# Layer 0's post-processing ends one group later, layer 1 begins on twelve key tiles of two heads

## The chip, the cores and the metric

The kernel runs on the 8 cores of one Trainium2 chip. Every core computes one of the 8 batch entries; the cores share nothing but the masks and weights that each loads for itself. The metric is the device time of the slowest core in microseconds, the median of several runs. TensorE is PE here, VectorE is DVE, ScalarE is ACT, GpSimd is POOL and SyncE is SP.

## What is computed

Two layers over 2048 nodes with 256 features and 4 heads of 64 features. Layer 0 is attention in which the 2048 keys are cut into 8 chunks of 256, each with its own softmax; the chunks' contexts are added. Then come the output projection, the residual, a layer norm with gamma and beta, another residual and a layer norm. Layer 1 is graph attention whose score is a sum of a term of the query and a term of the key.

```python
q, k, v = x @ Wq.T + bq, x @ Wk.T + bk, x @ Wv.T + bv          # 4 heads
scores = clip(einsum(q, k by chunks of 256) / 8, -10, 10)
scores = where(mask == 0, -10, scores)
attn = softmax(scores, within the chunk)
out = einsum(attn, v) @ Wo.T + bo + x
x1 = layernorm(x + layernorm(out) * gamma + beta)
# layer 1
Wh = (x1 @ W) by heads
e = a_src . Wh[i] + a_dst . Wh[j];  e = where(e > 0, e, 0.2 * e)
alpha = softmax(where(adj != 0, e, -inf), over j)
return layernorm(x1 + elu(alpha @ Wh))
```

## The kernel before

**Layer 0.** The queries are taken in NG = 4 groups of 512. A group has 8 chunks x 4 heads = 32 units (u = 0 to 31 in a group, k = 0 to 127 over all). A unit has two PE parts: its scores (four 512-column matmuls, line 770) and, four units later, its context (32 short matmuls, line 789). In between DVE clips and masks (line 1289), ACT takes the exponential (918) and POOL subtracts what the high half of a probability holds (531), or DVE in one unit of eight (1297, `low_by_vector`). ACT scales a context by its denominator (960) and DVE adds it up (1314). All engines run their own instructions in the order in which the program issues them.

**Jobs on PE beside the units.** `side_jobs()` writes out by hand at which unit a job of another stage is issued between scores and context, and over how many units it is spread: the projections Q, K, V; T1 (transposes of a group's context), Wo (output projection, two halves), T2 (transposes of x1), AB (the node scores of layer 1), AT (their rows), Wh (x1 @ W, two halves) and the maxima of the key terms. Two PSUM banks serve all jobs in turn. The elementwise part of a group's post-processing is spread over units by `post` on DVE and on ACT and by conditions on POOL: residual and statistics, spread (`bn_aggr`, line 1187), norm factors on POOL, first normalisation on ACT, gamma and residual on POOL (`norm_out`), second statistics, second factors, second normalisation on ACT (933). In the kernel before the second half of this for group g - 1 lies near the end of group g, and T2, AB and AT of a group are issued two groups later, those of the last two groups after layer 0.

**Layer 1.** Nine passes, each a head and 1024 queries (the last two 512), over 16 key tiles of 128. `SEQ` lists the 144 pairs (pass, key tile) in order, m counts them. For a tile ACT makes a step buffer (`step`, 1014: relu of query term + key term, by which DVE sees where the sum is positive), DVE masks it with the adjacency (`mask1`, 1344) and, for a narrow tile, makes a second operand (1348). PE then adds the tile's products to PSUM (`sums1`, 837 and 842): a wide tile has 130 and 65 columns, a narrow one 65 and 65. No engine runs more than four tiles ahead of PE. The value operands are pieces of w: `products` (Wh times two exponentials of the key term, POOL 619 or DVE 1325), `w_high` (a bf16 copy on ACT, 1002) and `products_low` (the rest, POOL 626 or DVE 1332). At the end of a pass DVE scales its sums (`scale1`, 1363 to 1376).

**The beginning of layer 1.** The exponentials need the maximum of all key terms, which the last group supplies late. So passes 0 and 1 begin on the first 8 key tiles (`PT`) with exponentials relative to the maximum of these ("early max"), in two pieces of w, and `fit` on ACT (1043) multiplies their sums in PSUM to the final maximum before key tile 8. The same two pieces are later made again with the final exponentials for passes 2 and 3. `w_high`s have places in the list of steps:

```python
SEQ = ([(p, jt) for p in range(EARLY) for jt in range(PT)] + [(p, jt) for p in range(EARLY) for jt in range(PT, NT)] +
       [(p, jt) for p in range(EARLY, len(PASSES)) for jt in range(NT)])
BY_VECTOR = (2, 3)
W_HIGH_AT = {19 + 8 * i: 4 + i for i in range(len(W_PIECES) - 4)}
```

The last group's normalisation runs on DVE in `post_last` beside the first six masks.

## Time and profile before

| | us |
|---|---|
| three timed runs, median | 604.67 |
| lowest and highest | 602.88, 607.15 |
| the profiled execution | 604.96 |
| its slowest core (core 0), first to last instruction | 603.2 |
| its fastest core | 592.2 |
| busy on core 0: PE, DVE, ACT, POOL | 512.3, 494.5, 465.6, 328.3 |

All rows are of core 0 of the profiled execution; times count from its first instruction. Layer 0's units run from about 21 us to 371 us, layer 1's first matmul is at 380 us, its last at 592 us. "Busy" is the time in which an engine works; a matmul's record overlaps the next one's by some 0.1 us, so tile times are read from start to start. PEclk is the clock that TensorE was granted, as a share of 2.4 GHz; it knows two levels, 2.4 and 1.2 GHz, so 0.90 means a fifth of the time at the lower one.

### The profile page before, as it was taken

How to read it: one execution, taken by the hardware profiler on the slowest of the kernel's cores; microseconds unless marked ns; L12 is line 12 of the kernel's file. 1: busy time of each engine (PE TensorE's matmuls, PEld its weight loads, DVE VectorE, ACT ScalarE, POOL GpSimd, SP SyncE). 2: the span in 40 equal slices, each digit the busy share in tenths (PEclk: the TensorE clock that was granted, in tenths of full speed). 3: DMA queues.
4: the chain of work that ended last, by engine and by line, in shares of the span. 5: the costliest groups of instructions: out<-in, count | busy, mean ns of one | idle time of the engine just before them, and what ended most of it. 6: DMA issues, size and time to landing. Idle time of an engine off the chain costs nothing.

```text
span 603.2 us, 21538 instructions; the slowest of 8 cores (592.2 to 603.2 us)
## 1 busy us (share of the span) xinstructions
PE 512.3 (85%) x9166; PEld 423.8 (70%) x9166; DVE 494.5 (82%) x888; ACT 465.6 (77%) x923; POOL 328.3 (54%) x226
## 2 busy tenths in 40 slices
PE   3799799889887899988998886889678879999992
PEld 2577577667565567656776655779678878999992
DVE  1478779788989988899889895646999999999974
ACT  1388767789788997979987987466976857988694
POOL 0176545676898978898968987520543540000102
PEclk9899989999999999999999989979978988999997
DMA  8533826232123322133412003010110141101013
GB/s 191 138 90 95 134 64 193 47 102 67 46 76 93 107 72 72 37 95 84 142 37 69 5 2 75 33 37 3 37 37 2 39 141 38 38 11 30 4 39 104
DMA packets 32191, 41.13 MB, mean 68 GB/s; under 512 B 2592, under 2 KB 20704, under 8 KB 32096
## 3 DMA queue, kind: packets, MB, share of 16 engines
q1 hardware_dynamic: 31120, 38.97, 23.8%
q8 instruction: 72, 1.18, 0.8%
q10 hardware_dynamic: 976, 0.79, 0.6%
q14 instruction: 23, 0.19, 0.1%
HBM read 29.23 MB, written 4.23 MB: 55 GB/s over the span
## 4 chain that ended last, share of the span: by engine, by line
PE 38%; DVE 23%; ACT 17%; issue 11%; DMA 6%; SPq 2%; POOL 2%; DVEq 0%; ACTq 0%; POOLq 0%
PE ps L837 11%; PE ps L789 7%; DVE room L1289 7%; PE ps L842 6%; PE ps L770 6%; ACT room L918 5%; DVE room L1344 5%; DMA room<-room 4%; ACT ps L960 4%; PE ps L713 3%; ACT room L1014 3%; PE ps L671 3%; DVE room L1314 2%; DVE edge L1119 2%; SPq L413 1%
## 5 line engine op out<-in xcount | busy, mean ns | idle before, releaser
L531 POOL TENSOR_TENSOR room<-room 128x1024 f16<-128x1024 f32 x112 | 217.5, 1951 | 96.0 <-ACT room L918 89.7
L837 PE MATMUL ps<-room 128*128 128x130 bf16 (+3 forms) x2048 | 173.3, 216 | 22.1 <-DVE room L1344 12.4
L918 ACT ACTIVATE room<-room,consts 128x1024 f32<-128x1024 f32 x128 | 148.9, 1163 | 48.2 <-DVE room L1289 46.9
L789 PEld LDWEIGHTS ps<-room 128*128 128x128 bf16 (+1 forms) x4096 | 138.8, 99 | 60.2 <-issue 41.9
L1289 DVE SCALAR_TENSOR_TENSOR room<-ps,clip_hi 128x1024 f32<-128x1024 f32 x128 | 155.0, 1211 | 20.5 <-PE ps L770 19.4
L789 PE MATMUL ps<-room 128*128 128x65 bf16 (+1 forms) x4096 | 145.6, 194 | 30.7 <-DVE room L1314 25.8
L1014 ACT ACTIVATE room<-adj_in,b_step 128x1024 bf16<-128x1024 f32 (+1 forms) x144 | 141.6, 1043 | 31.3 <-DVE room L1344 28.9
L837 PEld LDWEIGHTS ps<-room 128*128 128x128 bf16 x2048 | 133.7, 100 | 24.9 <-DVE room L1344 15.6
L770 PE MATMUL ps<-room 128*128 128x512 f16 x512 | 133.8, 384 | 9.8 <-DMA room<-room 9.8
L842 PE MATMUL ps<-room,edge 128*128 128x65 bf16 x1376 | 129.2, 197 | 0.0
L1344 DVE TENSOR_TENSOR room<-room,edge 128x1024 bf16<-128x1024 bf16 (+1 forms) x144 | 102.8, 747 | 12.6 <-ACT room L1014 8.7
L842 PEld LDWEIGHTS ps<-room,edge 128*128 128x128 bf16 x1376 | 110.5, 101 | 0.4 <-issue 0.4
L960 ACT ACTIVATE ps<-ps,rden 128x64 f32<-128x64 f32 x448 | 101.2, 299 | 5.9 <-DVE rden L1304 5.4
L770 PEld LDWEIGHTS ps<-room 128*128 128x128 f16 x512 | 42.1, 99 | 42.3 <-DMA room<-room 7.2
L1314 DVE TENSOR_TENSOR room<-ps,room 128x256 f32<-128x256 f32 x112 | 46.6, 416 | 15.8 <-ACT ps L960 15.3
L573 POOL TENSOR_SCALAR var<-mv 128x4 f32<-128x4 f32 (+1 forms) x11 | 2.8, 252 | 97.2 <-DVE mv L1187 96.6
L842 PE MATMUL ps<-room 128*128 128x65 bf16 (+1 forms) x672 | 47.3, 197 | 0.0
L671 PE MATMUL ps<-xt_wh,w_t 128*128 128x256 f32 x128 | 36.1, 405 | 9.9 <-DMA xt_wh<-xT 8.2
L1119 DVE TENSOR_SCALAR edge<-adj_in 128x1024 bf16<-128x1024 int32 x32 | 32.6, 1020 | 12.4 <-DMA adj_in<-adjT 12.4
L842 PEld LDWEIGHTS ps<-room 128*128 128x128 bf16 x672 | 42.5, 99 | 0.0
L671 PEld LDWEIGHTS ps<-xt_wh,w_t 128*128 128x128 f32 x128 | 25.8, 204 | 18.0 <-issue 9.0
L1348 DVE TENSOR_TENSOR room<-room,edge 128x1024 bf16<-128x1024 bf16 x42 | 34.8, 828 | 1.4
(124 smaller groups left out, 504.5 us busy)
## 6 DMA issues: line engine op xcount, KB each, us to landing
adj_in<-adjT SPq DMA_DIRECT2D x32, 512.0 KB, 4.1
...
```

The lines of the kernel that those rows point to most:

```text
L531: nc.gpsimd.tensor_tensor(probs_lo[:, k % LOWS, :, :], probs[:, k % PROBS, :, :], probs_hi[:, k % PROBS, :, :], ALU.subtract).then_inc(s_l ...
L671: last = nc.tensor.matmul(o[:, cols], w_t[:, "QK".index(kind), f, p * P:p * P + P], x_t[:, g, f, cols], start=(f == 0), stop=(f == FT - 1))
L770: last = nc.tensor.matmul(ps[:, 2 * (k % 2) + j, :], k16[:, c, h, j * P:j * P + P], q16[:, g % 2, part, h, :], start=(part == 0), stop=(pa ...
L789: last = nc.tensor.matmul(ps[:, 4 + k % 2, t * DV:t * DV + width], p[:, slot, j, t * P:t * P + P], v[:, c, h, j, :], start=(j == 0 and t = ...
L837: last = nc.tensor.matmul(o[:, 0:DX if both else DV], g_bufs[:, m % 4, tok], w[:, h, jt, 0:DX if both else DV], start=first, stop=False, s ...
L842: last = nc.tensor.matmul(o[:, DV:DX], rest, w[:, h, jt, DV:DX], start=False, stop=False, skip_group_check=True)
L918: nc.scalar.activation(probs[:, k % PROBS, :, :], probs[:, k % PROBS, :, :], ACT.Exp, scale=0.125, bias=consts[:, 0:1]).then_inc(s_e0, 1)
L960: last = nc.scalar.activation(o if c else ctx0[:, g % 2, t, h * D:h * D + D], o, ACT.Copy, scale=rden[:, k % 4, t:t + 1])
L1014: nc.scalar.activation(step_bufs[:, m % 4, 0:n * P], a_bc[:, i % 2, at:at + n * P], ACT.Relu, scale=STEP, bias=b_step[:, h, jt:jt + 1]).th ...
L1289: nc.vector.scalar_tensor_tensor(out=probs[:, k % PROBS, :, :], in0=ps[:, 2 * (k % 2):2 * (k % 2) + 2, :], scalar=-CLIP, in1=clip_hi[:, (g ...
L1314: nc.vector.tensor_tensor(acc, o, acc, ALU.add).then_inc(s_add, 1)
L1344: nc.vector.tensor_tensor(g_bufs[:, m % 4, 0:n * P], step_bufs[:, m % 4, 0:n * P], there, ALU.logical_and).then_inc(s_g, 1)
```

## The change

- The post-processing of a group g - 1 now ends within group g: Wo is one unit per half (u = 9, 10), residuals, statistics, factors and normalisations move to units 10 to 24, T2 comes at 26 and 27, AB at 29 and 30 of the same group; AT and Wh of group g - 2 move to 2 and 12 to 17. POOL's bias additions move to 26 and 28 for every group.
- The tail of layer 0: unit 125's low part is made by DVE (its last one, 127, still is). The early maximum covers 12 key tiles (`KNOWN`) and its jobs and AT of group 2 stand between the last contexts. T1 of the last group is copied by ACT instead of DVE.
- SP stores x1 of a group in the next group's last chunk and loads the first two rows of query terms (`load_a`) right after the masks are made.
- Layer 1: passes 0 and 1 run over 12 key tiles before anything of the last group is needed. Passes 2 and 3 (the same heads) use the same pieces and are fitted too, so four passes are fitted and no piece is made twice. `PIECES` has six of eight key tiles and four of four. The order of tiles interleaves passes 2, 3 and 4 around the fits. DVE makes the products of the first piece; POOL makes the rest in order.
- Key tiles 5 and 7 of passes 0 and 1 (and 9 and 11 as before) are narrow: wide tiles are 0 to 3 and the even ones.
- The step has no factor of 2^30 any more, so `b_step` goes.
- In `post_last` the masks of eleven tiles stand between the steps of the last normalisation.

```diff
 def low_by_vector(k):
-    return k % LOW_EVERY == LOW_EVERY - 1 or k == UNITS - 1
+    return k % LOW_EVERY == LOW_EVERY - 1 or k == UNITS - 3
 
...
 def wide(p, jt):
 
+    if p < EARLY and jt < KNOWN:
+        return jt < GT or jt % 2 == 0
     if p < H:
-        return jt % 2 == 0 or p < EARLY and jt < PT
+        return jt % 2 == 0
...
     for g in range(1, NG):
-        at = [(("T1", g - 1, 0), 6, 1), (("T1", g - 1, 1), 7, 1), (("Wo", g - 1, 0), 9, 2), (("Wo", g - 1, 1), 11, 2)]
+        at = [(("T1", g - 1, 0), 6, 1), (("T1", g - 1, 1), 7, 1), (("Wo", g - 1, 0), 9, 1), (("Wo", g - 1, 1), 10, 1),
+              (("T2", g - 1, 0), 26, 1), (("T2", g - 1, 1), 27, 1), (("AB", g - 1, 0), 29, 2)]
         if g >= 2:
-            at += [(("T2", g - 2, 0), 4, 1), (("T2", g - 2, 1), 5, 1), (("AB", g - 2, 0), 13, 2),
-                   (("AT", g - 2, 0), 16, 1)]
+            at += [(("AT", g - 2, 0), 2, 1), (("Wh", g - 2, 0), 12, 3), (("Wh", g - 2, 1), 15, 3)]
         if g + 1 < NG:
             at += [(("Q", g + 1, 0), 18, 4), (("Q", g + 1, 1), 22, 4)]
-        if g >= 2:
-            first, n = (26, 2) if g + 1 < NG else (18, 4)
-            at += [(("Wh", g - 2, 0), first, n), (("Wh", g - 2, 1), first + n, n)]
-        if g + 1 == NG:
-            at += [(("early max", 0, 0), 27, 1), (("early max", 1, 0), 31, 1)]
         jobs += [(job, PER_G * g + u, n) for job, u, n in sorted(at, key=lambda a: a[1])]
     return jobs
...
+LAST_JOBS = [("early max", 0, 0), ("early max", 1, 0), ("AT", NG - 2, 0), ("T1", NG - 1, 0), ("T1", NG - 1, 1),
+             ("Wo", NG - 1, 0), ("Wo", NG - 1, 1), ("Wh", NG - 2, 0), ("Wh", NG - 2, 1), ("T2", NG - 1, 0),
+             ("T2", NG - 1, 1), ("AB", NG - 1, 0), ("max", 0, 0), ("max", 1, 0), ("Wh", NG - 1, 0), ("Wh", NG - 1, 1),
+             ("AT", NG - 1, 0)]
...
+SEQ = (tiles_of(0, range(KNOWN)) + tiles_of(1, range(KNOWN)) +
+       tiles_of(0, range(KNOWN, NT)) + tiles_of(1, range(KNOWN, NT)) +
+       tiles_of(2, range(KNOWN)) + tiles_of(3, range(GT)) + tiles_of(2, range(KNOWN, NT)) +
+       tiles_of(3, range(GT, KNOWN)) + tiles_of(4, range(GT)) + tiles_of(3, range(KNOWN, NT)) +
+       tiles_of(4, range(GT, NT)) + [(p, jt) for p in range(5, len(PASSES)) for jt in range(NT)])
...
+PIECES = [(0, 0, PT), (0, PT, GT), (1, 0, PT), (1, PT, GT), (0, KNOWN, GT), (1, KNOWN, GT),
+          (2, 0, PT), (2, PT, PT), (3, 0, PT), (3, PT, PT)]
+BY_VECTOR = (0,)
+EARLY_PIECES = 4
+W_HIGH_AT = {7: 1, 9: 2, 13: 3, 18: 4, 19: 5, 29: 6, 37: 7, 45: 8, 53: 9}
+FIT_AT = {20: 0, 27: 1, 47: 2, 63: 3}
...
                 if 1 <= g < NG - 1 and c >= 6:
                     stack_q(g + 1, c - 6)
                 if g >= 2 and c == 0:
-                    store_x1(g - 2)
-                if g >= 2 and c == 1:
                     load_x(g)
-                if g >= 2 and c == 5:
+                if g >= 2 and c == 3:
                     store_a(g - 2)
+                if g >= 1 and c == 7:
+                    store_x1(g - 1)
...
-            store_x1(NG - 2)
-            sp.wait_ge(s_edge, STEPS)
             sp.wait_ge(s_as, DMA * 2)
             for i in range(EARLY):
+                sp.wait_ge(s_edge, STEPS - 1 + i)
                 load_a(i)
             store_a(NG - 2)
...
                 if not low_by_vector(k):
                     low0(k)
-                if u in (30, 31) and g < NG - 1:
-                    add_biases(g, u - 30)
-                if g >= 1 and u in (15, 27):
-                    if u == 15 and g >= 2:
+                if u in (26, 28):
+                    add_biases(g, u // 2 - 13)
+                if g >= 1 and u in (12, 21):
+                    if u == 12 and g >= 2:
                         pool.wait_ge(s_x1, g - 1)
-                    norm_factors(GT, s_lnf if u == 15 else s_ln2)
-                if g >= 1 and u in (13, 16):
-                    add_beta(g - 1, u // 3 - 4)
-                if g >= 1 and u in (20, 21, 22, 23):
-                    norm_out(g - 1, u // 2 - 10, u % 2)
-                if g >= 2 and u == (30 if g + 1 < NG else 22):
+                    norm_factors(GT, s_lnf if u == 12 else s_ln2)
+                if g >= 1 and u in (13, 14):
+                    add_beta(g - 1, u - 13)
+                if g >= 1 and u in (15, 16, 17, 18):
+                    norm_out(g - 1, (u - 15) // 2, (u - 15) % 2)
+                if g >= 2 and u == 19:
                     ones_of_wh(g - 2)
...
+            products_low(0)
             for i in range(2):
-                add_biases(NG - 1, i)
...
+                add_beta(NG - 1, i)
+            pool.wait_ge(s_x1, NG - 1)
+            norm_factors(GT, s_lnf)
+            ones_of_wh(NG - 2)
+            whole(1)
+            products(2)
+            norm_factors(GT, s_ln2)
+            products_low(2)
+            whole(3)
+            ones_of_wh(NG - 1)
+            for r in range(EARLY_PIECES, len(PIECES)):
+                whole(r)
...
             for k in range(UNITS - CTX_LAG, UNITS):
                 context0(k)
+                if k < UNITS - 1:
+                    side(LAST_JOBS[k - UNITS + CTX_LAG])
...
+                h, made = PASSES[p][0], narrow_before(m)
+                both = wide(p, jt)
                 r = piece(p, jt)
...
+                if r is not None:
                     pe.wait_ge(s_wh, r + 1)
                     pe.wait_ge(s_wlo, r + 1)
...
-                if jt == PT and p < EARLY:
+                if jt == KNOWN and p < FITTED:
                     pe.wait_ge(s_fit, p + 1)
...
+            for f in range(FT):
+                side(("T1", NG - 1, f))
+            for i in range(2):
+                side(("Wo", NG - 1, i))
+            sums(0, 2)
+            side(("Wh", NG - 2, 0))
+            sums(2, 3)
+            side(("Wh", NG - 2, 1))
+            sums(3, 10)
+            for f in range(FT):
+                side(("T2", NG - 1, f))
+            sums(10, 12)
+            side(("AB", NG - 1, 0))
+            sums(12, 13)
...
+            side(("Wh", NG - 1, 0))
+            sums(14, 15)
+            side(("Wh", NG - 1, 1))
+            sums(15, 18)
             side(("AT", NG - 1, 0))
-            for m in range(EARLY * PT, len(SEQ)):
-                sums1(m)
+            sums(18, len(SEQ))
...
-                if u in (19, 20):
-                    i = u - 19
+                if u in (14, 15):
+                    i = u - 14
...
-                if u in (31, 32):
-                    i = u - 31
+                if u in (23, 24):
+                    i = u - 23
...
                         nc.scalar.activation(exps[:, :, :], gat_nd0[:, :, :], ACT.Exp, scale=by,
                                              bias=consts[:, 1:2]).then_inc(s_xy0, 1)
-            for job in DRAIN_JOBS:
-                side(job)
+                    side(("AT", NG - 2, 0))
+            for f in range(FT):
+                side(("T1", NG - 1, f))
...
+                nc.scalar.activation(step_bufs[:, m % 4, 0:n * P], a_bc[:, i % 2, at:at + n * P], ACT.Relu,
+                                     bias=ab[:, 1, h, jt:jt + 1]).then_inc(s_st, 1)
...
-                act.wait_ge(s_o1, (p + 1) * PT)
+                act.wait_ge(s_o1, M_AT[p, KNOWN - 1] + 1)
...
+                    o = ps[:, 3 * (p % 2) + k0:3 * (p % 2) + k1, 0:ns * DX].rearrange("p k (s d) -> p k s d", d=DX)
...
+            side_after = {3: [("Wh", NG - 2, 0)], 4: [("Wh", NG - 2, 1)], 11: [("T2", NG - 1, 0), ("T2", NG - 1, 1)],
+                          16: [("Wh", NG - 1, 0)], 17: [("Wh", NG - 1, 1)], 21: [("AT", NG - 1, 0)]}
...
+            for m in range(len(SEQ)):
                 p, jt = SEQ[m]
                 step(m)
-                if m == 21:
-                    side(("AT", NG - 1, 0))
-                if m == 18:
-                    fit(1)
+                if m == 15:
+                    exponentials()
+                for job in side_after.get(m, ()):
+                    side(job)
                 if m in W_HIGH_AT:
                     w_high(W_HIGH_AT[m])
+                if m in FIT_AT:
+                    fit(FIT_AT[m])
...
-                if u in (11, 13) and j == 2:
-                    resid(("Wo", g, u // 2 - 5))
-                if u in (12, 14) and j == 2:
-                    i = u // 2 - 6
+                if u in (10, 11) and j == 2:
+                    resid(("Wo", g, u - 10))
+                if u in (11, 12) and j == 2:
+                    i = u - 11
                     dve.wait_ge(s_rs, 2 * g + i + 1)
                     statistics(z, (2 * i, 2 * i + 1), 2 * i)
-                if u in (25, 26) and j == 2:
-                    i = u - 25
+                if u in (19, 21) and j == 2:
+                    i = u // 2 - 9
                     dve.wait_ge(s_z, 2 * g + i + 1)
                     statistics(z, (2 * i, 2 * i + 1), 2 * i)
-                if u in (15, 27) and j == 0:
+                if u in (12, 21) and j == 2:
                     spread(GT)
-                if u == PER_G + 14 and j == 2:
+                if u == PER_G - 1 and j == 2:
                     copy_ab(("AB", g, 0))
-                if g == NG - 3 and j == 2 and u in (PER_G + 16, PER_G + 28):
-                    greatest(u == PER_G + 28, "early max", s_ge, slice(0, PT))
+                    if g == NG - 2:
+                        greatest(0, "early max", s_ge, slice(0, KNOWN))
...
                 for i in range(2):
-                    mask1(i)
                     resid(("Wo", g, i))
                     dve.wait_ge(s_rs, 2 * g + i + 1)
                     statistics(z, (2 * i, 2 * i + 1), 2 * i)
-                for m in range(2, 4):
-                    mask1(m)
+                    mask1(i)
                 dve.wait_ge(s_x1, g)
                 spread(GT)
+                masks(2, 3)
...
-                copy_ab(("AB", NG - 2, 0))
+                masks(3, 6)
...
+                    masks(6 + i, 7 + i)
                 settled()
                 statistics(z, range(GT))
                 spread(GT)
-                for m in range(4, 6):
-                    mask1(m)
+                masks(8, 11)
...
                 if k == UNITS + 1:
+                    greatest(1, "early max", s_ge, slice(0, KNOWN))
+                if k == UNITS + 2:
                     o = filled(("early max", 1, 0))
                     nc.vector.tensor_copy(gat_b0[:, :], o[:, 0:H]).then_inc(s_ge, 1)
                     dve.wait_ge(s_ge, 4)
...
+                    nc.vector.tensor_tensor(gat_nd0[:, :, :], gat_b0[:, :].unsqueeze(2).to_broadcast([P, H, KNOWN]),
+                                            ab[:, 1, :, 0:KNOWN], ALU.subtract).then_inc(s_ge, 1)
+
+            dve.wait_ge(s_xy0, 2)
+            nc.vector.tensor_scalar(gat_y0[:, :, :], gat_y0[:, :, :], -1.0, None, ALU.mult).then_inc(s_y0, 1)
+            dve.wait_ge(s_wh1, NG - 2)
+            dve.wait_ge(s_whc, 2 * (NG - 2))
+            dve.wait_ge(s_y0, 1)
+            products(0)
             post_last()
...
+            masks(11, 13)
             copy_ab(("AB", NG - 1, 0))
             greatest(0, "max", s_gv, slice(0, NT))
...
+            masks(13, 14)
             greatest(1, "max", s_gv, slice(0, NT))
...
+            masks(14, 15)
             o = filled(("max", 1, 0))
...
+            masks(15, 16)
             dve.wait_ge(s_xy, 3)
-            did(nc.vector.tensor_scalar(gat_y[:, :, :], gat_y[:, :, :], -1.0, None, ALU.mult))
+            nc.vector.tensor_scalar(gat_y[:, :, :], gat_y[:, :, :], -1.0, None, ALU.mult).then_inc(s_gy, 1)
```

## Rows read from the trace of the kernel before

**Rows 1.** windows of core 0: busy us (count) by engine, PEclk, DMA

```profile
380.00:424.00 44.00, 38.97 (x590) 36.74 (x591) 27.99 (x69) 25.95 (x37) 12.22 (x16) 0.92 0.05 15
424.00:506.30 82.30, 65.84 (x1537) 64.71 (x1538) 77.74 (x96) 62.97 (x63) 35.00 (x19) 0.90 0.18 54
506.30:567.00 60.70, 59.80 (x1540) 59.31 (x1537) 58.61 (x114) 51.63 (x54) 0.55 (x2) 1.00 0.07 21
117.10:198.60 81.50, 69.08 (x1193) 49.13 (x1194) 72.55 (x127) 69.54 (x171) 66.55 (x43) 1.00 0.28 77
198.60:281.30 82.70, 74.29 (x1237) 55.13 (x1234) 74.59 (x132) 73.23 (x182) 71.94 (x45) 1.00 0.28 79
```

**Rows 2.** PE in order of time, tile starts: start us, us, engine, line

```profile
523.19 0.23 PE L837 MATMUL ps<-room 128*128 128x65 bf16 x2
...
524.15 0.28 PE L837 MATMUL ps<-room 128*128 128x130 bf16 x2
...
525.54 0.22 PE L837 MATMUL ps<-room 128*128 128x65 bf16 x2
```

**Rows 3.** windows of line 837 alone on PE

```profile
424.00:506.30 82.30, 65.17 (x769) 0.90 0.18 54
```

**Rows 4.** PE in order of time, jobs of the last groups after layer 0

```profile
387.77 1.93 PE L726 MATMUL ps<-wa,xt_wh 128*128 128x8 f32 x16
389.55 3.70 PE L713 MATMUL ps<-w,xt_wh 128*128 128x256 f32 x16
...
397.94 1.07 PE L701 MATMUL ps<-ident,xk 128*128 128x128 f32 x8 [0.41 <-DVE xk L1265]
```

**Rows 5.** windows of line 1344 (masks) on DVE

```profile
424.00:506.30 82.30, 48.92 (x50) 0.90 0.18 54
```

**Rows 6.** windows of line 1348 (narrow tiles) on DVE

```profile
424.00:506.30 82.30, 23.00 (x25) 0.90 0.18 54
```

**Rows 7.** DVE in order of time: start us, us, line, operation, count

```profile
385.44 0.37 DVE L1187 BATCH_NORM_AGGREGATE mv<-stats 128x2 f32<-128x6 f32 x4
...
396.42 1.38 DVE L1265 TENSOR_SCALAR xk<-room,mv,rstd 128x256 f32<-128x256 f32 x4 [1.47 <-POOL shift L578]
...
423.02 0.69 DVE L1344 TENSOR_TENSOR room<-room,edge 128x1024 bf16<-128x1024 bf16 x1
...
438.17 3.27 DVE L1344 TENSOR_TENSOR room<-room,edge 128x1024 bf16<-128x1024 bf16 x2
```

**Rows 8.** POOL in order of time

```profile
366.04 3.48 POOL L537 TENSOR_TENSOR xk<-xk,bias_all 128x512 f32<-128x512 f32 x2
...
430.88 1.50 POOL L619 TENSOR_TENSOR room<-xt_wh,gat_x 128x520 f32<-128x520 f32 x1
...
438.25 2.63 POOL L626 TENSOR_TENSOR room<-room 128x1040 f16<-128x1040 f32 x1 [4.42 <-ACT room L1002]
```

**Rows 9.** PE in order of time, scores of two units of group 2

```profile
229.16 1.03 PE L770 MATMUL ps<-room 128*128 128x512 f16 x4
...
231.86 1.02 PE L770 MATMUL ps<-room 128*128 128x512 f16 x4
```

**Rows 10.** chain that ended last, between layers: start us, us, what

```profile
369.75 1.01 ACT xk L933 x2
...
371.24 6.77 DMA adj_in<-a_scratch
...
378.04 1.16 ACT room L1014
```

**Rows 11.** line 1297 on DVE: ns min/median/max, first and last start us

```profile
L1297 DVE TENSOR_TENSOR room<-room x16: 1210/1216/2261, 45.2 to 366.1; 128x1024 f16<-128x1024 f32 x16
```

**Rows 12.** ACT in order of time: a fit, a w_high, four steps

```profile
418.13 1.54 ACT L1043 ACTIVATE ps<-ps,gat_fit 128x390 f32<-128x390 f32 x4
...
427.33 1.07 ACT L1002 ACTIVATE room<-xk 128x1040 bf16<-128x1040 f32 x1
...
430.53 4.25 ACT L1014 ACTIVATE room<-adj_in,b_step 128x1024 bf16<-128x1024 f32 x4
```

229 lines of the change are left out of this document (62 added, 167 removed).

## The prediction

> **What bounds the kernel now.** The windows view comes first [rows 1]. In two groups of layer 0 (117.1 to 198.6 and to 281.3 us) PE is busy 69.08 of 81.50 and 74.29 of 82.70 us, DVE 72.55 and 74.59: two engines near 90%, neither with room to catch up. From 506.3 to 567 us PE works 59.80 of 60.70 us, so there nothing but PE matters. Between lies the stage that this change redraws. From 424 to 506.3 us PE is busy 65.84 of 82.30 us, DVE 77.74, or 94%: DVE sets the pace.
>
> What a tile costs PE alone is read where it never waits [rows 2]: a narrow key tile runs from 523.19 to 524.15 (0.96 us), a wide one from 524.15 to 525.54 (1.39 us). Line 837 issues 16 matmuls for a full tile, so its 769 in the window from 424 us [rows 3] are 48 tiles, by the code half wide and half narrow. They need 24 x 1.39 + 24 x 0.96 = 56.4 us and take 82.3: **25.9 us are lost there.** The 16 wide tiles before, from 380 us, need 22.2 us and the jobs of the last two groups about 13.5 [rows 4], which is 1.93 and 3.70 for group 2; 1.07, again about 1.9 and 3.7, and about 1 for maximum and rows, for group 3, of 44.00: 8 us lost.
>
> Why DVE is full after 424 us shows in its masks: 50 instructions of line 1344 take 48.92 us [rows 5], 25 of line 1348 23.00 [rows 6]. Undisturbed, one takes 0.69 [rows 7], the one at 423.02, so 75 need 51.7 of the 71.9 us: **20.2 us are blocking**. One case: two masks begin at 438.17 and take 3.27 us [rows 7], while POOL's 2.63 us subtraction runs from 438.25 to 440.88 [rows 8]; the second ends only after it.
> The Trainium skill states this as a rule ("SBUF — State Buffer", section "Who interferes with whom"): a VectorE instruction with two SBUF inputs and a GpSimd instruction that reads SBUF exclude each other, whichever starts first, for its whole length. The trace agrees (3.27 us against 2.63).
>
> **The change, part by part.** The sum is made against the profiled execution: 604.96 us, of which core 0's span is 603.2; the median of the three timed runs, 604.67, lies 0.3 below.
>
> *Layer 0, groups.* Post-processing of a group now ends in the next group. Per group the jobs stay the same in number, except that group 1 gains T2 and the node scores: 1.07 + 1.93 = 3.0 us of PE [rows 4]. Price: group 2 already carries T2, scores and Wh (6.7 us of PE) more than group 1 and lasts only 1.2 us longer [rows 1], 0.18 us per us. So +0.5; at worst all 3.0, at best 0.
> The two Wo halves are now one unit each, not two. A unit with four such matmuls lasts 231.86 - 229.16 = 2.70 us [rows 9]; one matmul is 3.70 / 16 = 0.23 [rows 4], so a unit without any lasts 1.78 on PE and one with eight 3.62. PE's total is unchanged (10.8 us for four units), but DVE needs 74.59 / 32 = 2.33 per unit [rows 1], so the two emptied units cannot run at 1.78: 1.1 per group, 3.3 in all if nothing is caught up. On the other side statistics and spread leave the full units 25 to 27. I take +1.5, between -2 and +4. POOL's steps are packed into units 12 to 18, so its subtractions fall behind; it was busy 71.94 of 82.70 us [rows 1], which leaves 0.3 us per unit to recover. Contexts run four units after their scores, which hides it; without that cover DVE would wait for the residual sums at unit 21, a us or so per group, inside the 4.
> *Queues.* SP stores group 2's rows within group 3 and then loads the first two source rows, each behind the masks that free its buffer. Today the chain goes from ACT's second normalisation of group 2 through that load, 6.77 us, to the first step [rows 10]. It leaves the chain. What is late next: the last addition, then T1, its copies (now ACT's, ahead of the first w_high) and Wo's 3.70 us, ahead of tile 0 in PE's queue as before. They end when the load did, so its 6.77 us buy nothing by themselves. The first mask now stands behind residual and statistics: +0.3 us, between -1 and +1.5. T2 of group 2 leaves this gap too, but no PE work is in the chain there [rows 10], so it buys nothing.
> *The tail of layer 0.* Unit 125's subtraction moves from POOL to DVE, in front of the last clip. Such a one takes 1.216 us as a rule and 2.261 at most [rows 11], that one beside POOL's bias additions, 3.48 us for two [rows 8]; these are now earlier, so I take 1.2. The early maximum sits between the last contexts (+0.9, as PE waits for DVE there), and one pair of ACT's second normalisations, 1.01 us [rows 10], leaves (-1.0). Sum +1.1, between 0 and +3.
>
> *Layer 1, PE.* The node scores of group 2, 1.93 us, leave the stretch after 380 us (Wh stays). Four tiles of passes 0 and 1 turn from wide to narrow: 4 x (1.39 - 0.96) = 1.7. Together **-3.6 us**; PE is the filled engine there (38.97 of 44.00 us), so this counts. At worst 1.7 of it goes again, as the four tiles cost DVE 4 x 0.69; DVE has that room before 424 us (27.99 of 44.00).
> *Layer 1, remaking.* Ten pieces of eight key tiles become six of eight and four of four. After 424 us POOL has four full pieces and two halves instead of six full ones: a full one is about 1.5 + 1.5 + 2.6 us [rows 8], so one piece, 5.6 of the 35.00 us that POOL was busy [rows 1], goes. Blocking in proportion: 20.2 x 5.6 / 35.0 = -3.2; the half-length instructions outlast a mask by little, so I take **-3.8**, between 0 (the same blocks come beside other masks) and -6.
> *Clock.* The mean granted clock is 0.90 of 2.4 GHz in that stretch [rows 1], so 8.2 us of full clock are lost at the lower level of 1.2, with PE waiting on DVE ahead of it. I take one fifth back: -1.7, between +2 and -5.
> *Two more fits*, 1.54 us each on ACT [rows 12], in front of steps. ACT has 48 steps of 1.06 us, four fits, and w_high copies of up to 1.07 [rows 12], some 63 us, in a stretch of 78; four tiles of the next pass cover each fit on PE. But ACT also waits in its queue for pieces 4 and 5, which POOL can make only after Wh of group 3, with steps 19 and 20 behind it, masks and PE behind those. +1.0, between 0 and +4.
> *The chain of the last normalisation.* Eleven masks stand in it, and POOL's pieces 1 to 3 run beside it. Its first spread starts at 385.44 and the x1 at 396.42 [rows 7]. Seven more masks are about 5 us; PE has four more tiles ahead of T2, about 4.7. Taken as 0, between -1 and the third rival.
>
> Sum: +0.5 + 1.5 + 0.3 + 1.1 - 3.6 - 3.8 - 1.7 + 1.0 = -4.7, so 604.96 - 4.7 = **600.3 us**.
>
> **The rivals.** *First: the losses collapse.* If DVE gets room, PE no longer waits at each scaling of a pass, the clock stays up, and half of the 25.9 us comes back, 13 instead of 3.8 + 1.7 - 1.0 = 4.5: 591.8 us. For it: after 506.3 us, where POOL is idle, the clock is 1.00 and PE hardly waits [rows 1]. Against it: the lookahead stays four tiles, and ACT's 63 us is a floor above PE's 56.4.
> *Second, slower: lumps in layer 0.* A Wo unit of 3.62 us leaves DVE without scores for 3.62 - 2.33 = 1.3 us; with both engines near 90% none of it is caught up: 2.6 us per group, 7.8 instead of 1.5, and group 1's jobs cost 3.0 instead of 0.5. That is +8.8: 609.1 us. It ends above the time of before as soon as some half of this is exposed. For it: the shares in rows 1. Against it: the 0.18 us per us that group 2 shows.
> *Third: masks in the chain.* If POOL's pieces 1 to 3, 16 key tiles or 11.2 us, block the chain one for one, x1 comes 11.2 + 5 us later against 4.7 of cover; PE, which has 5 us of slack there already counted as lost, idles about 6 us more and falls to half clock once, 1.7: 608 us.
> The Trainium skill's rule above (same page and section) says so most plainly: by it a mask that meets such an instruction waits for all of it, which speaks against masks in a chain beside POOL's products.
> That the change doesn't do what it says is no case of its own: the instructions that go are gone from the code.
>
> **How the numbers follow.** Forecast 0.45, first rival 0.25, second 0.17, third 0.13. About 1% (598.6 and 610.7 around the median) is what a measurement of this kernel tells from no change. Below it lie the first rival and the lower flank of the forecast, 0.25 + 0.13; above it the far halves of the second and third, 0.15. The range takes in the first rival's 591.8 and the second's 609.1, with a little for their own bounds: 591 to 611.
>
> **What would show it.** Right: tiles 16 to 64 in 4 to 6 us less, masks with less time over 0.69 apiece, node scores once between tiles 0 and 16, no load of source rows in the chain before the first step, groups of layer 0 within 1 us of today's. Wrong: groups of 84 us or more (second rival); PE idle ahead of the last T2 for over 5 us (third); ACT idle before w_high of piece 4 for several us with PE waiting behind; or tiles 16 to 64 in under 73 us at a clock near 1.00 (first).

## The result, and the profile after

The changed kernel is slower: 623.58 us median of four runs (619.24 to 640.12) against 604.07 of the kernel before on the same chip, a ratio of **1.0295** (95% interval 1.0247 to 1.0343); the ratio leaves out the one disturbed run of 640.12. Forecast was 600.3, at most 611. The profiled execution took 619.24 us; its slowest core is core 4 with 617.4.

The windows of core 4 of the changed kernel, as in [rows 1]: groups 1 to 3 of layer 0, the gap between the layers, tiles 0 to 15, 16 to 63, 64 to 111.

```profile
116.40:203.50 87.10, 74.80 (x1215) 53.90 (x1216) 73.54 (x126) 72.70 (x178) 67.47 (x44) 0.96 0.32 76
203.50:290.10 86.60, 74.87 (x1241) 55.19 (x1238) 74.69 (x132) 73.23 (x183) 69.77 (x46) 1.00 0.32 75
290.10:383.20 93.10, 76.91 (x1354) 56.38 (x1349) 77.60 (x147) 77.01 (x199) 69.36 (x46) 1.00 0.28 57
383.20:393.80 10.60, 7.62 (x24) 6.02 (x25) 4.89 (x10) 7.74 (x15) 3.42 (x2) 0.68 0.00 1
393.80:437.40 43.60, 35.41 (x573) 33.43 (x573) 29.56 (x61) 21.66 (x29) 16.59 (x21) 0.88 0.05 14
437.40:518.10 80.70, 65.44 (x1540) 63.95 (x1538) 67.31 (x93) 62.09 (x72) 28.93 (x19) 0.89 0.24 48
518.10:581.30 63.20, 59.86 (x1543) 59.40 (x1540) 60.06 (x116) 55.05 (x59) 0.88 (x3) 1.00 0.10 28
```

Group 2 carries the same jobs as before with the same busy times on DVE and ACT (74.69 against 74.59, 73.23 against 73.23), and lasts 86.60 us where [rows 1] has 82.70: no work was added there, only waits.

The cores reach group 1 up to 8 us apart, so stages are compared by their median over the eight cores. The table was worked out from the starts of the scores and tiles in each profiled execution. g1 to g3: groups of layer 0 (g3 up to its last context); gap: from that end to key tile 0; T2: from the same end to the last second transposes, so it takes in the gap and the first tiles; then key tiles 0-15, 16-31, 32-63, 64-111; span: the eight cores' median; g3*: the last group on those cores alone whose TensorE clock stays at 2.4 GHz all through it (one to six of the eight, in E11 none).

```
us              g1    g2    g3   gap    T2   0-15 16-31 32-63 64-111  span    g3*
before        82.0  82.8  89.1   8.6  26.4   43.1  29.1  52.7   60.6  597.1   89.1
changed       87.2  86.5  93.8  10.8  38.1   43.4  29.2  49.5   62.1  611.4   93.1
E1 order      87.4  85.6  93.1  10.9  38.0   41.8  29.2  49.9   62.6  611.7   92.3
E2 Wo alone   82.6  83.1  89.4  10.8  28.4   43.9  27.0  53.1   65.0  604.1   89.4
E3 g1, g2     82.7  82.8  94.4  11.2  38.2   41.8  29.2  48.1   62.1  604.7   93.4
E4 Wh early   87.4  86.5  93.1  10.0  33.3   39.6  29.2  48.3   62.9  606.2   93.0
E5 E1+E3+E4   82.2  82.8  92.7  10.0  33.4   39.7  29.2  48.9   62.5  596.9   92.7
E6 relief     85.5  84.5  91.0  10.4  37.4   43.4  29.2  48.4   62.9  606.7   91.0
E7 T2 later   86.3  85.7  93.3  10.6  37.9   43.4  29.2  49.4   61.8  610.3   93.2
E8 masks out  87.9  86.5  96.1  10.0  26.6   39.8  28.4  49.4   62.9  609.4   93.0
E9 E5+relief  82.1  82.8  93.6  10.0  33.4   39.6  29.2  48.2   62.3  600.1   91.4
E10 +bias     82.3  82.8  93.4  10.0  33.4   39.5  29.2  48.5   62.4  596.7   91.8
E11 bias      87.1  86.7  93.8  10.6  37.7   43.4  29.2  49.0   62.1  613.2      -
E12 E5+AB     82.0  82.8  92.0   9.7  33.0   38.8  29.2  49.1   62.1  596.3   92.0
E13 +bias     82.2  82.8  93.6   9.7  33.1   39.7  29.2  49.1   62.4  598.0   92.5
E14 spread    82.7  82.8  94.9   9.7  33.0   39.6  29.2  48.3   62.5  603.4   92.8
E15 E6+E7     84.0  83.6  94.4  10.1  37.1   43.4  29.2  48.4   62.2  605.8   91.2
```

The columns g1 and g3 hold TensorE's clock besides the edits: in these groups it falls to 1.2 GHz for some us on some cores and not on others, in another pattern in every profiled execution. Of the changed kernel, cores 0, 4 and 7 keep 2.4 GHz through the last group and take 93.1 us, so 4.0 of its 4.7 us are there without the clock; of those that lose it, the slowest take 96.1. E4 and E8 issue the same program up to there and differ by 3.0 us in g3 and by nothing in g3*. The windows of the last group on two cores of E9, core 1 and then core 0, show the size of it:

```profile
279.60:371.00 91.40, 79.22 (x1380) 59.28 (x1377) 78.81 (x148) 80.28 (x206) 71.73 (x47) 1.00 0.26 62
277.80:372.30 94.50, 82.24 (x1379) 61.35 (x1376) 78.98 (x148) 80.22 (x205) 71.71 (x47) 0.96 0.24 59
```

**13.6 us were lost in layer 0** (5.2 + 3.7 + 4.7), 2.2 in the gap; layer 1 gains 3.2 at tiles 32 to 63 and gives 1.5 back behind them. Where layer 0 waits, DVE in order of time shows, units 15 to 19 of group 2 (start us, us, [idle before <- who ended it]):

```profile
247.21 2.28 DVE L1285 TENSOR_TENSOR room<-room 128x1024 f16<-128x1024 f32 x1 [0.69 <-ACT room L924]
...
258.53 0.75 DVE L1168 BATCH_NORM_STATS2 stats<-room 128x6 f32<-128x256 f32 x2 [2.46 <-POOL room L568]
```

and POOL beside it:

```profile
246.52 1.89 POOL L536 TENSOR_TENSOR room<-room 128x1024 f16<-128x1024 f32 x1
248.37 2.26 POOL L542 TENSOR_TENSOR xk<-xk,beta_all 128x512 f32<-128x512 f32 x1
250.59 1.27 POOL L563 TENSOR_TENSOR room<-room,gamma_all 128x512 f32<-128x512 f32 x1
251.83 2.34 POOL L536 TENSOR_TENSOR room<-room 128x1024 f16<-128x1024 f32 x1
254.13 1.29 POOL L563 TENSOR_TENSOR room<-room,gamma_all 128x512 f32<-128x512 f32 x1
255.36 1.91 POOL L536 TENSOR_TENSOR room<-room 128x1024 f16<-128x1024 f32 x1
257.21 1.28 POOL L568 TENSOR_TENSOR room<-room,xk 128x512 f32<-128x512 f32 x1
```

POOL never rests here: between its subtraction for one unit (line 536, a split from here on) and the next one stand one or two packed steps, and the statistics, with the next clip behind them, wait 2.46 us for line 568. Unit 15's split on DVE first waits for ACT, which has two pairs of normalisations packed there, and then takes 2.28 us instead of 1.2 [rows 11] beside two of POOL's.

In the gap TensorE tells the story. Changed kernel, core 4; then the kernel before, core 0:

```profile
385.35 1.06 PE L702 MATMUL ps<-ident,room 128*128 128x128 f32 x8 [2.17 <-DVE room L1302]
387.25 6.72 PE L714 MATMUL ps<-w_t 128*128 128x256 f32 x16 [0.83 <-ACT w_t L902]
```

```profile
371.31 1.07 PE L701 MATMUL ps<-ident,xk 128*128 128x128 f32 x8
373.64 1.11 PE L701 MATMUL ps<-ident,room 128*128 128x128 f32 x8 [1.25 <-ACT xt_wh L896]
375.94 3.69 PE L713 MATMUL ps<-w_t 128*128 128x256 f32 x16 [1.19 <-DVE w_t L1464]
```

The second transposes of group 2 (371.31) stood in this gap before. Now PE waits 2.17 us there, and most of the output projection behind it runs at 1.2 GHz: 6.72 us where it took 3.69. On the eight cores it takes 5.1 to 6.7 us. All eight cores of the changed kernel show the lower level within 10 us of layer 0's end; of the kernel before only cores 1 and 6, whose gap is 9.5 us, against 8.2 to 8.8 on the others.

Behind the first tiles ACT loses time on the changed kernel, and DVE's masks behind it:

```profile
387.95 4.25 ACT L1016 ACTIVATE room<-adj_in,ab 128x1024 bf16<-128x1024 f32 x4
400.06 0.60 ACT L907 ACTIVATE xt_wh<-ps 128x512 f32<-128x512 f32 x1 [7.86 <-PE ps L714]
400.55 1.14 ACT L1016 ACTIVATE room<-adj_in,ab 128x1024 bf16<-128x1024 f32 x1
403.25 0.60 ACT L907 ACTIVATE xt_wh<-ps 128x512 f32<-128x512 f32 x1 [1.56 <-PE ps L714]
403.75 3.21 ACT L1016 ACTIVATE room<-adj_in,ab 128x1024 bf16<-128x1024 f32 x3
```

```profile
401.72 0.69 DVE L1321 TENSOR_TENSOR room<-room,edge 128x1024 bf16<-128x1024 bf16 x1 [2.08 <-ACT room L1016]
404.92 0.76 DVE L1321 TENSOR_TENSOR room<-room,edge 128x1024 bf16<-128x1024 bf16 x1 [2.50 <-ACT room L1016]
```

Steps 4 and 5 stand in ACT's queue behind the copies of the third group's projections (Wh), which PE makes behind tiles 1 and 2. ACT idles 7.86 and 1.56 us, and two masks that stand in the chain of the last normalisation wait 4.6.

The masks themselves did get shorter. Windows of line 1321 and 1325 on DVE, which answer to [rows 5] and [rows 6]:

```profile
437.40:518.10 80.70, 42.40 (x48) 0.89 0.24 48
```

```profile
437.40:518.10 80.70, 17.77 (x24) 0.89 0.24 48
```

72 of them take 60.17 us; undisturbed they need 72 x 0.69 = 49.7, so 10.5 us are blocking where there were 20.2. But the 48 tiles, still 24 narrow and 24 wide, take 80.70 us on this core. The waits of the same stretch (in total, times, longest) show what came instead:

```profile
DVE room L1321 <- ACT room L1016: 8.2, 9, 2.2
...
ACT ps L1045 <- PE ps L844: 7.2, 2, 6.9
DVE room L1321 <- PE ps L844: 4.6, 3, 2.5
```

DVE, busy 67.31 us against 77.74, now waits for steps; ACT stands 6.9 us in one of the added fits (line 1045) for the tile that it needs, with steps behind it; and the clock is 0.89, where [rows 1] has 0.90.

### The profile page after: what moved, and what is told of

The parts are those of the page before. It is cut to its first block, busy times and chain, and to the rows that moved or that the text cites. A ratio compares the mean times of both kernels' runs of the same rounds, so it can differ in the third digit from the quotient of the medians.

```text
span 617.4 us, 21555 instructions; the slowest of 8 cores (606.7 to 617.4 us)
## 1 busy us (share of the span) xinstructions
PE 516.4 (84%) x9166; PEld 425.6 (69%) x9166; DVE 489.7 (79%) x886; ACT 466.9 (76%) x933; POOL 319.2 (52%) x228
## 4 chain that ended last, share of the span: by engine, by line
PE 34%; DVE 21%; ACT 20%; issue 14%; POOL 4%; DMA 4%; SPq 2%; DVEq 0%; ACTq 0%; POOLq 0%
PE ps L839 9%; ACT room L924 6%; PE ps L844 6%; PE ps L790 5%; DVE room L1277 5%; ACT ps L966 5%; DVE room L1321 4%; PE ps L771 4%; PE ps L714 4%; ACT room L1016 3%; PE ps L672 3%; DMA room<-room 3%; DVE room L1302 2%; DVE stats L1168 2%; DVE edge L1106 1%
## 5 line engine op out<-in xcount | busy, mean ns | idle before, releaser
L839 PE MATMUL ps<-room 128*128 128x130 bf16 (+3 forms) x2048 | 171.4, 215 | 26.8 <-DVE room L1321 15.4
L790 PE MATMUL ps<-room 128*128 128x65 bf16 (+1 forms) x4096 | 146.1, 195 | 31.7 <-DVE room L1302 29.4
L1016 ACT ACTIVATE room<-adj_in,ab 128x1024 bf16<-128x1024 f32 (+1 forms) x144 | 141.2, 1044 | 17.8 <-DVE room L1321 16.9
L839 PEld LDWEIGHTS ps<-room 128*128 128x128 bf16 x2048 | 133.6, 100 | 30.4 <-issue 18.4
L844 PE MATMUL ps<-room,edge 128*128 128x65 bf16 (+1 forms) x1312 | 122.5, 197 | 0.0
L1321 DVE TENSOR_TENSOR room<-room,edge 128x1024 bf16<-128x1024 bf16 (+1 forms) x144 | 98.7, 714 | 26.2 <-ACT room L1016 18.6
L844 PEld LDWEIGHTS ps<-room,edge 128*128 128x128 bf16 x1312 | 104.6, 100 | 0.0
L844 PE MATMUL ps<-room 128*128 128x65 bf16 x736 | 51.8, 197 | 0.0
L844 PEld LDWEIGHTS ps<-room 128*128 128x128 bf16 x736 | 46.6, 99 | 0.0
L626 POOL TENSOR_TENSOR room<-room 128x1040 f16<-128x1040 f32 (+1 forms) x10 | 18.5, 1849 | 53.1 <-ACT room L1002 53.1
L672 PE MATMUL ps<-xt_wh,w_t 128*128 128x256 f32 x128 | 38.4, 426 | 8.9 <-DMA xt_wh<-xT 8.4
```

What stands on the lines that cost most here:

```text
L672: last = nc.tensor.matmul(o[:, cols], w_t[:, "QK".index(kind), f, p * P:p * P + P], x_t[:, g, f, cols], start=(f == 0), stop=(f == FT - 1))
L790: last = nc.tensor.matmul(ps[:, 4 + k % 2, t * DV:t * DV + width], p[:, slot, j, t * P:t * P + P], v[:, c, h, j, :], start=(j == 0 and t = ...
L839: last = nc.tensor.matmul(o[:, 0:DX if both else DV], g_bufs[:, m % 4, tok], w[:, h, jt, 0:DX if both else DV], start=first, stop=False, s ...
L844: last = nc.tensor.matmul(o[:, DV:DX], rest, w[:, h, jt, DV:DX], start=False, stop=False, skip_group_check=True)
L1016: nc.scalar.activation(step_bufs[:, m % 4, 0:n * P], a_bc[:, i % 2, at:at + n * P], ACT.Relu, bias=ab[:, 1, h, jt:jt + 1]).then_inc(s_st, 1)
L1321: nc.vector.tensor_tensor(g_bufs[:, m % 4, 0:n * P], step_bufs[:, m % 4, 0:n * P], there, ALU.logical_and).then_inc(s_g, 1)
```

## Experiments

**E1 to E4** take one suspect each. E1, one index swapped on GpSimd:

```
-norm_out(g - 1, (u - 15) // 2, (u - 15) % 2)
+norm_out(g - 1, (u - 15) % 2, (u - 15) // 2)
```

> The changed kernel with one thing reordered: GpSimd's four steps of a group at units 15 to 18 run as scale, add, scale, add (half by half) and no longer scale, scale, add, add, so that the first half that VectorE's statistics at unit 19 wait for is ready one unit (2.6 us) earlier. Theory (the packing: VectorE's statistics stand 2.5 us behind GpSimd three times): the wait goes, each of the three groups gains 2 to 2.5 us, 616 to 618 us in all. Rival (the lumps on TensorE are what costs, and the wait only shows where they collect): the units of the statistics get shorter, a later unit gets longer, 622 to 624 us.

Ratio 1.0206 (1.0148 to 1.0264), below the changed kernel's 1.0295, with intervals that overlap. The 2.46 us wait is gone: unit 19 of group 2 lasts 2.78 us and no longer 4.95. But unit 25 grows from 3.26 to 4.32, and group 2 gains 0.9 us, group 3 0.7; in group 1 the median gains nothing, the one core at full clock in both runs 0.9. The wait showed a lag; by itself it was worth less than half of its length.

E2, in the kernel before:

```
-(("Wo", g - 1, 0), 9, 2), (("Wo", g - 1, 1), 11, 2)
+(("Wo", g - 1, 0), 9, 1), (("Wo", g - 1, 1), 10, 1)
```

> The kernel before with one part of the change alone: each half of the output projection in one unit (units 9 and 10) and no longer in two; all that follows stays at its unit. Second rival of the prediction (the lump leaves VectorE without scores, 2.6 us a group): 607 to 612 us, and the groups of layer 0 take 84 to 85 us. Theory (the lump costs 1.7 us at units 9 and 10 and most of it comes back by unit 14; the packing behind it is what costs): 603 to 606.5 us.

Ratio 1.0035 (0.9998 to 1.0072); groups +0.6, +0.3, +0.3. Units 9 and 10 of group 2 cost 1.7 us, of which 0.3 are left at unit 14. The second rival's mechanism is refuted. (The gap of 10.8 in this row is another matter: on four cores the load of the source rows lands late, and ACT's first step waits 5.7 to 6.2 us for it, against 1.9 to 2.7 on the others.)

E3, all steps of groups 1 and 2 at their old units (in short):

```
+if g + 1 == NG: T2 26, 27; AB 29; Wo 9, 10
+else:           T2, AB, AT, Wh of g - 2 and Wo of g - 1 as before
+fast = g == NG - 2      # GpSimd, ScalarE, VectorE likewise
```

> The changed kernel in which only the last group of layer 0 has the packed schedule; in groups 1 and 2 every step of the post-processing, with its transfers, stands at its unit of the kernel before. Theory (the packed schedule costs 6.0, 4.1 and 2.8 us in the three groups, by the pace of the clips; nothing of it comes back later): groups 1 and 2 take 81.5 and 82.7 us again, 612 to 615 us in all. Rival (the loss sits in the end of layer 0 and in layer 1, and the groups' longer times are made up by a shorter wait there): over 620 us.

Ratio 1.0109 (1.0040 to 1.0179); groups 82.7 and 82.8. So the new schedule of groups 1 and 2 costs what the two groups show, 8.2 us, and little of that came back: the last group is 0.6 us longer (0.3 at full clock), the gap 0.4. Here and in what builds on it (E5, E9, E10, E12 to E14) the last group also carries the second transposes and node scores of group 1, as in the kernel before.

E4, third group's projections in the drain, that is, between layer 0's last contexts and key tile 0 (in short):

```
-AT, T1, T1, Wo, Wo, [tiles 0, 1] Wh0 [tile 2] Wh1 [tiles 3 to 9] T2
+AT, Wh0, T1, T1, Wh1, Wo, Wo, [tiles 0 to 9] T2
```

> The changed kernel in which the two projections of the third group's nodes run on TensorE while layer 0 drains (one ahead of the transposes of the last group, one between them and the output projection) and no longer behind key tiles 1 and 2. Theory for layer 1 (the masks that stand in the chain of the last normalisation wait 4.6 us for steps that ScalarE makes late because it waits for those projections; TensorE stands idle and at half clock in the drain meanwhile): tile 0 begins 1 to 2 us later after layer 0's end, the second transposes come 3 to 6 us earlier against it, key tile 32 comes 2 to 5 us earlier, 618.5 to 622 us in all. Rival (the chain itself, with the masks that are in it, sets the time, whatever the order of these projections): key tile 32 as late as now or later, 623 to 626 us.

Ratio 1.0209 (1.0077 to 1.0342), too wide to tell by itself; by stages T2 comes 4.8 us earlier, tile 16 is reached 3.8 us sooner after tile 0, and the gap is shorter, not longer as expected, since PE keeps its clock on all eight cores (here core 1):

```profile
380.56 1.97 PE L714 MATMUL ps<-w,xt_wh 128*128 128x256 f32 x8
382.89 1.06 PE L702 MATMUL ps<-ident,room 128*128 128x128 f32 x8 [0.36 <-DVE room L1302]
384.21 1.99 PE L714 MATMUL ps<-w,xt_wh 128*128 128x256 f32 x8 [0.25 <-ACT w_t L900]
386.04 3.62 PE L714 MATMUL ps<-w_t 128*128 128x256 f32 x16
```

The 3.96 us of work added to the gap are free: 2.4 us of them fill PE's two waits (2.17 and 0.83 us, now 0.36 and 0.25), and the projection behind them takes 3.62 us and not 5.1 to 6.7. Tiles 0 to 15 are rid of that work.

**E5: E1 in the last group, E3 and E4 together.**

> The changed kernel with the three edits of the first runs together: groups 1 and 2 of layer 0 as in the kernel before, GpSimd's steps of the last group half by half, the third group's node projections in the drain. Theory (the costs are separate: groups 1 and 2 cost 8 to 9 us, the late projections 4 to 5 us): what is left is the last group, 4 to 5 us dearer than before, against a layer 1 that is 4 us shorter than before, 603 to 608 us. Rival (the gains of the two runs overlap, since both let the same drain begin with a fuller queue): 609 to 613 us.

Ratio 0.9988 (0.9932 to 1.0044): the time of before again. The gains add up; layer 1 with the gap is 3.8 us shorter than before, the last group 3.6 longer.

**E6 to E8.** E6:

```
-return k % LOW_EVERY == LOW_EVERY - 1 or k == UNITS - 3
+return ... or k >= PER_G and k % PER_G in (13, 17)     # and E1's order
```

> The changed kernel with GpSimd's steps half by half, as in the first run of that kind, and besides two more of a group's 32 splits of probabilities (units 13 and 17) made by VectorE and not by GpSimd, in groups 1 to 3: 3.8 us of GpSimd's work less in the stretch where its nine packed steps stand, 2.4 us of VectorE's more. Theory (GpSimd has more to do between units 12 and 21 than those units last, and hands its lag on whatever the order): each group gains 1.5 to 3 us, 613 to 618 us. Rival (TensorE's lumps and the exchange between engines at units 26 to 30 set the pace, VectorE has nothing to spare): each group loses 1 to 2.5 us, 623 to 628 us.

Ratio 1.0158 (1.0072 to 1.0245); groups 1.7, 2.0 and 2.8 us shorter than the changed kernel's (the last 2.1 at full clock), twice or more what the order alone gave in E1. So GpSimd's queue held up a part of that stretch: 2.0 of the 3.7 us of group 2.

E7 (in short):

```
-T2 26, 27, AB 29 (of g - 1);  AT 2
+T2 0, 1,   AB 4  (of g - 2);  AT 8       # groups 0 and 1 alone
```

> The changed kernel with one part undone: the second transposes and the node scores of the first two groups run at units 0, 1, 4 and 5 of the next group and no longer at 26, 27, 29 and 30 of their own, where each waits for what another engine has just made; all the packing at units 9 to 24 stays. Theory (by the pace of the clips units 27 to 30 cost 3.1 us of the 4.1 of group 2): groups 1 and 2 get 2.5 to 3 us shorter each, groups 2 and 3 get at most 1 us of it back at their beginning, 616 to 619 us. Rival (the packing at units 9 to 24 left a lag that shows at units 27 to 30 whatever runs there): groups as long as now, 621 to 625 us.

Ratio 1.0182 (1.0104 to 1.0260); groups 1 and 2 only 0.9 and 0.8 us shorter. Units 29 and 30 stay long (3.24 and 3.26 us, before 2.70 and 2.06) with no transposes in them.

E8, on E4 (in short):

```
-[tiles 0 to 9] T2 [10, 11] AB [12] max ...   # eleven masks in the chain
+[tiles 0 to 5] T2 [6, 7]   AB [8]  max ...   # six
```

> The kernel with the third group's node projections in the drain, and besides five of the eleven masks (tiles 6 to 10, with two narrow ones, some 4.8 us of VectorE's time) taken out of the chain of the last normalisation and made after it; TensorE runs the second transposes ahead of tile 6 and no longer ahead of tile 10. Theory (third rival of the prediction: every mask in the chain delays the second transposes by its own time, and what follows them is a row of hand-overs that nothing hides): second transposes 4 to 5 us earlier, key tile 32 comes 2 to 4 us earlier, 612 to 616 us. Rival (the tiles that are taken out ahead are missed as filling later on, so that only the order changes): key tile 32 within 1 us of where it is without it, 616 to 620 us.

Ratio 1.0168 (1.0090 to 1.0246). T2 comes 6.7 us earlier than in E4, and key tile 32 only 0.6 us earlier (0 to 31: 68.2 against 68.8). PE's wait ahead of T2 for the x1 grew, on core 1 from 3.3 us (E4, first fence) to 6.8 (E8):

```profile
PE ps L702 <- DVE xk L1251: 3.3, 1, 3.3
```

```profile
PE ps L702 <- DVE xk L1249: 6.8, 1, 6.8
```

Masks taken out of the chain are missed as tiles to fill it. The third rival's price is refuted; nor does its sign show, since PE waits 1.8 to 3.3 us ahead of the last T2 on the changed kernel, not over 5.

**E9 to E11.** E9 is E5 with two more splits on VectorE in the last group; E10 adds the last group's bias additions behind the last split; E11 is the changed kernel with the bias additions alone at their old units (in short).

```
E9  +k in (UNITS - 19, UNITS - 15)
E10 -if u in (26, 28): add_biases(g, ...)      # last group
E10 +for i in range(2): add_biases(NG - 1, i)  # after the loop over units
E11 -if u in (26, 28)
+   +if u in (30, 31) and g < NG - 1           # and as E10 in the last group
```

> The kernel with the three edits together, and in the last group of layer 0 two more splits of probabilities (units 13 and 17) made by VectorE and not by GpSimd. Theory (GpSimd's lag is what the packed last group still pays for): the last group gets 1.5 to 2 us shorter, a ratio of 0.993 to 0.998 to the kernel before. Rival (in the group with no queries to project VectorE is as late as GpSimd): the last group within 0.5 us, a ratio of 0.998 to 1.003.

> The kernel of the run before this one, and besides GpSimd's two additions of the bias in the last group made after its last split, as in the kernel before, and no longer at units 26 and 28. Theory (each addition of 1.3 to 1.7 us delays a split behind it, and slows VectorE's masks and bounds that run beside it, 1.80 us for one that takes 0.39 elsewhere): the last group another 1 to 1.5 us shorter, nothing of it given back since GpSimd stands idle 11.7 us in the drain, a ratio of 0.990 to 0.996. Rival (the additions then delay the products' low part and so key tile 0): the drain longer by what the group gains, a ratio of 0.993 to 0.999.

> The changed kernel with GpSimd's two additions of the bias alone put back to units 30 and 31 (in the last group behind its last split). Theory (units 27 to 31 are long by these additions and not by the second transposes, as the run with those moved let see): groups 1 and 2 0.5 to 1 us shorter, since what units 29 and 30 lose comes back by half at units 0 and 1 of the next group; group 3 1.5 to 2 us shorter; 619.5 to 622 us. Rival (the second transposes' hand-overs are what costs there after all): groups within 0.3 us, 622 to 625 us.

Ratios 0.9987 (0.9951 to 1.0023), 1.0008 (0.9981 to 1.0036) and 1.0281 (1.0192 to 1.0370): three misses of the theory by the time. In E9 the last group is 1.3 us ahead of E5 at unit 28 and 0.9 behind at the end of unit 30, and what lies between is the clock: on the three cores that keep 2.4 GHz units 29 and 30 take 5.8 us and the group ends 1.3 us ahead of E5, near the 1.5 to 2 expected; on the five others the clock falls there and they take 7.4 to 9.0. So relief works in the last group too, and why the clock falls there is open. In E11 unit 30 of group 2 gets 1.1 us shorter and units 0 and 1 of the next group 1.2 longer: an addition costs GpSimd 1.3 to 2.3 us wherever it stands.

**E12 to E14** (in short) look for the last group's 3.6 us. E12: E5 with T2 at 28 and 29, and the node scores behind the drain's first context; E13: besides, the bias additions as in E10; E14: E12 with the packing ahead of unit 25 undone as far as T2 leaves room.

```
E12 -T2 26, 27; AB 29, 30
E12 +T2 28, 29; [context 124] AB [context 125] early max ...
E14 -Wo 9, 10;     factors 12, 21; GpSimd 15 to 18; statistics 19, 21
E14 +Wo 9+10, 11+12; factors 15, 23; GpSimd 18 to 21; statistics 21, 23
```

> The kernel with the three edits together, and besides, in the last group of layer 0 the second transposes two units later (28 and 29) and the node scores with their copy not in the group at all but behind the first context of the drain; the maximum that starts from them moves with them. Theory (what keeps the last group 3.6 us dearer than before is the extra work of TensorE, 4.1 us of transposes and node scores that follow each other by hand-over while nothing else can go past them; in the drain TensorE has idle time): the last group 2 to 3.5 us shorter, the drain 0 to 1.5 us longer, a ratio of 0.992 to 0.998 to the kernel before. Rival (the packed schedule up to unit 25 has left a lag that any later work meets, as when GpSimd was relieved in this group and nothing came of it): the last group within 1 us, the drain longer, a ratio of 0.999 to 1.006.

> The kernel of the run before this one, and besides GpSimd's two additions of the bias in the last group behind its last split. Theory: 0.3 to 1 us less than that run, since the additions met the node scores at units 26 to 30 before and now stand where GpSimd is idle; a ratio of 0.990 to 0.998. Rival (they move their cost with them, as in the first two groups): within 0.3 us of that run.

> The kernel with the node scores in the drain, and the two units that this sets free used to unpack the last group: each half of the output projection over two units again (9 to 12), first statistics at 12 and 14, factors at 15, GpSimd's additions at 13 and 16, its four steps at 18 to 21, second statistics at 21 and 23, second transposes still at 28 and 29. Theory (the packing ahead of unit 25 is what the last group pays for: 1.7 us at units 9 to 12 and about 1 us at 14 to 21): the last group 1.5 to 3 us shorter, a ratio of 0.994 to 0.998 to the kernel before. Rival (the time of a group follows from the work in it, so that what one unit saves another one takes): the last group within 1 us, a ratio of 0.999 to 1.004.

Ratios 1.0010 (0.9980 to 1.0040), 1.0016 (0.9986 to 1.0045), 1.0012 (0.9975 to 1.0048); the last group lasts 92.0, 93.6 and 94.9 us against E5's 92.7, at full clock 92.0, 92.5 and 92.8. By the ratios the rival held each time; without the clock the node scores are worth 0.7 us, and neither of the other two edits adds to that. In E14 the clips stand as in the kernel before until unit 18 and are 3.2 us behind by unit 30.

**E15: E6 and E7 together, in the changed kernel.**

> The changed kernel with two edits that each made layer 0 shorter, together: GpSimd's steps half by half with two more splits on VectorE, and the second transposes and node scores of the first two groups in the next group. Theory (two separate prices, some 2 us a group for GpSimd's packed steps and 0.9 us in groups 1 and 2 for TensorE's added jobs and their hand-overs): groups of 84.5, 83.7 and 91 us, a ratio of 1.010 to 1.014 to the kernel before, so that 3 of the 3.7 us of group 2 are told. Rival (what one saves the other takes, as in the last group): groups 1 and 2 as with the first edit alone, 85.5 and 84.5 us, a ratio of 1.014 to 1.019.

Ratio 1.0137 (1.0041 to 1.0234); groups 1 and 2 take 84.0 and 83.6 us: the two prices add up there. The last group's 94.4 is the clock again: on the one core that keeps 2.4 GHz it takes 91.2 us, as in E6 (91.0).

No version beats the kernel before; E5, E9, E10 and E12 to E14 equal it.

## Why the prediction was wrong, step by step

**Layer 0, groups: the step that failed.** Predicted +2.0 (with the tail +3.1), measured +13.6, 0.7 of it by the clock in the last group. Of its terms, the halves of the output projection were right: 1.2 us by E2 against 1.5, and the second rival, which priced them at 7.8, was wrong although its total lay nearest: its sign, groups of 84 us or more, came from another cause. The scores and transposes, priced at 0.18 us per us from group 2, cost 0.8 to 1.5 a group (E7; E15 against E6). The sentence that broke is the one on GpSimd: that contexts run four units after their scores, "which hides" the lag of its packed steps. For the contexts it held: on all eight cores of the changed kernel every split of GpSimd in groups 1 to 3 ended at least 1.9 us ahead of its context (lines 536 and 790). But nothing covers what waits for the packed steps themselves, as the second statistics did 2.46 us with the next clip behind them; nine such steps lay within ten units. The price was 1.7 to 2.1 us a group (E6, the last group at full clock), not "a us or so" inside the range, and ending that one wait was worth 0.9 of it (E1). For group 2 this tells 2.0 + 0.9 + 0.3 of 3.7 us. Open: some 1.4 us of group 1, 0.5 of group 2, and some 1.6 of the last group's 4.0; on E5's last group relief is worth 1.3 us (E9) and the node scores 0.7 (E12), which no run puts together.

**Queues.** "T2 of group 2 leaves this gap too, but no PE work is in the chain there, so it buys nothing": wrong. It filled PE's wait; without it the projection ran mostly at half clock, 5.1 to 6.7 us on the eight cores for 3.69. The gap grew by 2.2 us, and E4, which fills it with other work, shows the projection at 3.62 on all eight. This is no certainty either way: with T2 in the gap 4 of 16 cores fall to the lower level (before and E2), with nothing in its place 54 of 56 (the changed kernel, E1, E3, E6, E7, E11, E15).

**Layer 1, PE.** "PE is the filled engine there, so this counts" failed. PE's work fell as predicted, from 38.93 us (380.1 to 424.0 us of before) to 35.41, but the stage stayed at 43 us: waits took its place. Behind "Wh stays" it was not followed what Wh's copies do in ACT's queue once steps 4 and 5 stand behind them. E4, which takes Wh out, gives 3.8 us back here; that is Wh's own time, so the -3.6 was not found again by it, and which wait keeps it stays open.

**Remaking and clock.** The blocking fell by 9.7 us, more than the -6 that bounded it. Tiles 16 to 63 gained 3.1 (81.8 to 78.7 by the medians), short of the 4 to 6 given. The step from blocking to time failed: DVE set the pace only until it had room. That steps and fits on ACT set it then is read from the waits alone; no run takes the fits, or the new order of the tiles, out. The clock gave nothing back (0.89 against 0.90). The Trainium skill's rule used there ("SBUF — State Buffer", section "Who interferes with whom") agrees with the masks in direction: with a sixth less of POOL's work beside them (28.93 us against 35.00) they lost half as much (10.5 against 20.2).

**Fits, chain, rest.** A fit does hold ACT, 6.9 us at most, inside what tiles 32 to 63 gained. The chain of the last normalisation was put at 0, and E8 finds no price for it; but four more tiles did not cover it, since from its first spread to the x1 it took 11.0 us before [rows 7] and takes 20.8 now:

```profile
396.52 0.37 DVE L1174 BATCH_NORM_AGGREGATE mv<-stats 128x2 f32<-128x6 f32 x4
...
417.32 3.79 DVE L1251 TENSOR_SCALAR xk<-room,mv,rstd 128x256 f32<-128x256 f32 x4 [0.59 <-POOL shift L583]
```

Tiles 64 to 111, put at 0, lost 1.5 us, all of it at tiles 68 to 76; on four cores PE waits 0.9 to 1.7 us for a mask at tile 72, and the cause is open.

In sum the medians give 13.6 + 2.2 + 0.3 - 3.1 + 1.5 = 14.5 us; the median span grew by 14.3.
